# Three waits of TensorE moved by a block, one subtraction and four casts moved to other engines

### What is the reference?

```python
xn = layernorm(x)                       # x: (16, 1024, 256) float32
# attn
Fg  = sigmoid(xn @ W_F);  t = xn @ W_t  # W_t: W_toP plus W_U*W_V summed
lam = sigmoid(Fg @ W_lam);  u = t @ B_mat
s   = scan(s = lam * s + u)             # along the 1024 tokens
h   = (t + s @ C_mat) @ W_fromP
# ffn, both weights ternary times a scale
r   = relu(bitlinear(xn, w_fc) + gate * (xn @ v.T @ fast_b.T @ u.T))
out = x + h + bitlinear(r * r, w_proj)
```

### What does the change do?

`c_product` goes behind `project` in block 7. On VectorE `y_scaled` goes from block 2 to block 1, `norm` from 7 to 6, `xT_low` from 1 to 0 and `guess` from 4 to 3. `fg_low` goes from GpSimd to VectorE. For blocks 0, 1, 3 and 5, `q_h` is no longer a copy of `q_buf` by VectorE: ScalarE squares `r_buf` a second time into it. `decay` on ScalarE goes from between relu and square of block 5 to the front of block 6.

```diff
--- before.py
+++ after.py
@@ -39,7 +39,9 @@
 CH = TOK // P
 UNROLL = 4
 LAG = 2
+ACT_CASTS = (0, 1, 3, 5)
 QR = 4
+DVE_CASTS = tuple(n for n in range(8) if n not in ACT_CASTS)
 EPS = 1e-5
 NEWTON = 3
 POOL_STEPS = 4 + 4 * NEWTON - 1
@@ -233,7 +235,8 @@
         p_ready = sem("p_ready")
         r_done = sem("r_done")
         q_done = sem("q_done")
-        qh_done = sem("qh_done")
+        qh_dve_done = sem("qh_dve_done")
+        qh_act_done = sem("qh_act_done")
         ql_done = sem("ql_done")
         q_used = sem("q_used")
         y_done = sem("y_done")
@@ -272,6 +275,10 @@
                     tile_steps(turn * UNROLL + k, k)
             for k in range(UNROLL):
                 tile_steps(NT - UNROLL + k, k)
+
+        def casts(i, h, of):
+
+            return at(i, len(of), sum(n <= h for n in of))
 
         def is_tile(i, n):
             return isinstance(i, int) and i == n
@@ -368,12 +375,6 @@
                         ins.then_inc(rstd_done, 1)
                 assert steps[0] == POOL_STEPS
 
-            def fg_low(i):
-
-                pool.wait_ge(fgh_done, at(i, 1, 1))
-                pool.wait_ge(decay_ready, at(i, 1, 0))
-                pool.tensor_tensor(fg_l[:, :], fg[:, :], fg_h[:, :], ALU.subtract).then_inc(fgl_done, 1)
-
             pool.wait_ge(ident_ready, 3)
             moments_of(0)
             pool.wait_ge(split_hi, 3)
@@ -381,12 +382,9 @@
                                (wlam_hl[:, PR:P], wlam_hl[:, 0:PR], wlam_nat[:, :]),
                                (cc_l[:, :], cc_h[:, :], cc_nat[:, :])):
                 pool.tensor_tensor(lo, of, hi, ALU.subtract).then_inc(split_lo, 1)
-            fg_low(0)
             moments_of(1)
 
             def tile_steps(i, k):
-                if not is_tile(i, NT - 1):
-                    fg_low(i + 1)
                 if not (isinstance(i, int) and i + 2 >= NT):
                     moments_of(i + 2)
 
@@ -443,6 +441,9 @@
             def relu(i, h):
                 act.wait_ge(p_ready, at(i, H, h + 1))
                 act.wait_ge(q_done, at(i, H, h - 1))
+                if (h - 2) % H in ACT_CASTS:
+                    act.wait_ge(qh_act_done, casts(i, h - 2, ACT_CASTS) if h >= 2 else at(i, len(ACT_CASTS), 0 if h else
+                                sum(n <= H - 2 for n in ACT_CASTS) - len(ACT_CASTS)))
                 act.activation(r_buf[:, h % 2, :], p_bank[h % 2][:, :], ACT.Relu,
                                scale=s1[:, h:h + 1]).then_inc(r_done, 1)
 
@@ -450,6 +451,9 @@
                 act.wait_ge(r_done, at(i, H, h + 1))
                 act.wait_ge(ql_done, at(i, H, h + 1 - QR))
                 act.activation(q_buf[:, h % QR, :], r_buf[:, h % 2, :], ACT.Square).then_inc(q_done, 1)
+                if h in ACT_CASTS:
+                    act.wait_ge(q_used, at(i, H, h + 1 - QR))
+                    act.activation(q_h[:, h % QR, :], r_buf[:, h % 2, :], ACT.Square).then_inc(qh_act_done, 1)
 
             act.wait_ge(ident_ready, 3)
             act.activation(sigmoid_ahead[:, :], c_half[:, :], ACT.Sigmoid)
@@ -504,26 +508,24 @@
                                    ACT.Copy).then_inc(prep_act, 1)
 
             def tile_steps(i, k):
-                last = is_tile(i, NT - 1)
+                first, last = is_tile(i, 0), is_tile(i, NT - 1)
                 for h in range(H):
-                    if h == 0 and not is_tile(i, 0):
+                    if h == 0 and not first:
                         t_high(i)
+                    if h == 6 and not last:
+                        decay(i + 1)
                     relu(i, h)
-                    if h == 5 and not last:
-                        decay(i + 1)
                     square(i, h)
-                    if is_tile(i, 0) and h == 0:
+                    if first and h == 0:
                         second_layer_out()
                         t_high(0)
-                    if last:
-                        continue
-                    if h == 0:
+                    if h == 0 and not last:
                         xT_high(i + 1, k + 1)
-                    if h == 2:
+                    if h == 2 and not last:
                         gates(i + 1)
-                    if h == 3:
+                    if h == 3 and not last:
                         z_high(i + 1, k + 1)
-                    if h == 4:
+                    if h == 4 and not last:
                         decay_low(i + 1)
 
             run_tiles(act, tile_steps)
@@ -550,6 +552,11 @@
                 dve.wait_ge(var_done, at(i, 1, 1))
                 dve.tensor_scalar(rstd[:, :].bitcast(I32), var_eps[:, :].bitcast(I32), -0.5, RSQRT_BITS,
                                   ALU.mult, ALU.add).then_inc(guess_done, 1)
+
+            def fg_low(i):
+                dve.wait_ge(fgh_done, at(i, 1, 1))
+                dve.wait_ge(decay_ready, at(i, 1, 0))
+                dve.tensor_tensor(fg_l[:, :], fg[:, :], fg_h[:, :], ALU.subtract).then_inc(fgl_done, 1)
 
             def norm(i, k, chunks):
                 dve.wait_ge(rstd_done, at(i, 1, 1))
@@ -598,8 +605,11 @@
             def split_q(i, h):
                 dve.wait_ge(q_done, at(i, H, h + 1))
                 dve.wait_ge(q_used, at(i, H, h + 1 - QR))
-                dve.tensor_copy(q_h[:, h % QR, :], q_buf[:, h % QR, :]).then_inc(qh_done, 1)
-                dve.wait_ge(qh_done, at(i, H, h + 1))
+                if h in ACT_CASTS:
+                    dve.wait_ge(qh_act_done, casts(i, h, ACT_CASTS))
+                else:
+                    dve.tensor_copy(q_h[:, h % QR, :], q_buf[:, h % QR, :]).then_inc(qh_dve_done, 1)
+                    dve.wait_ge(qh_dve_done, casts(i, h, DVE_CASTS))
                 dve.tensor_tensor(q_l[:, h % QR, :], q_buf[:, h % QR, :], q_h[:, h % QR, :],
                                   ALU.subtract).then_inc(ql_done, 1)
 
@@ -689,6 +699,7 @@
                 else:
                     ins = dve.tensor_tensor(low_rep[:, :, cols], low_nat[:, :, :], low_hr[:, :, :], ALU.subtract)
             ins.then_inc(low_ready, 1)
+            fg_low(0)
             z_low(0, 0)
             moments(1, 1)
             scales(s2, s2_half, s2_neg, HID, (abs2_done, KD), s2_ready)
@@ -717,28 +728,30 @@
                                           ).then_inc(wfrom_split, 1)
                         norm(1, 1, range(CH))
                         t_low(0)
-                        continue
-                    if h == 0:
+                    if h == 0 and not first:
                         t_low(i)
-                    if h == 1 and not last:
+                    if h == (1 if first else 0) and not last:
                         xT_low(i + 1, k + 1)
-                    if h == 2 and not is_tile(i, 0):
+                    if h == 1 and not first:
                         y_scaled(i - 1)
                     if h == 2 and two_more:
                         moments(i + 2, k + 2)
-                    if h == 4 and two_more:
+                    if h == 2 and not last:
+                        fg_low(i + 1)
+                    if h == 3 and two_more:
                         guess(i + 2)
                     if h == 4 and not last:
                         z_low(i + 1, k + 1)
                     if h == 5 and not last:
                         decay_sum(i + 1)
-                    if h == 5 and not is_tile(i, 0):
+                    if h == 5 and not first:
                         add_residual(i - 1, k - 1)
                     if h == 6 and not last:
                         scan(i + 1, k + 1)
-                    if h == 7 and two_more:
+                    if h == 6 and two_more:
                         norm(i + 2, k + 2, range(CH))
-                    split_q(i, h)
+                    if not (first and h == 0):
+                        split_q(i, h)
 
             run_tiles(dve, tile_steps)
             y_scaled(NT - 1)
@@ -912,19 +925,16 @@
                     hidden(i, k, h)
                     if first and h == 0:
                         second_layer_weights()
-                    if not last:
-                        if h == 0:
-                            turn_x(i + 1)
-                        if h == 2:
-                            gate_product(i + 1, k + 1)
-                        if h == 3:
-                            uz_product(i + 1, k + 1)
-                        if h == 4:
-                            decay_product(i + 1)
-                        if h == 6:
-                            t_product(i + 1, k + 1)
-                        if h == 7:
-                            c_product(i + 1)
+                    if h == 0 and not last:
+                        turn_x(i + 1)
+                    if h == 2 and not last:
+                        gate_product(i + 1, k + 1)
+                    if h == 3 and not last:
+                        uz_product(i + 1, k + 1)
+                    if h == 4 and not last:
+                        decay_product(i + 1)
+                    if h == 6 and not last:
```

(3 more changed lines are left out.)

### What does the profiler show before the change?

One profiled execution on the slowest core, in us unless ns is written; L12 is line 12 of the kernel. 1 busy time (PEld: TensorE's weight loads), 2 busy tenths in 40 slices (PEclk: granted clock), 3 DMA queues, 4 the chain that ended last, 5 costly groups with the idle time before them and its releaser, 6 DMA issues.

```text
span 832.2 us, 15341 instructions
## 1 busy us (share of the span) xinstructions
PE 802.6 (96%) x4752; PEld 693.0 (83%) x4752; DVE 661.9 (80%) x1232; ACT 490.6 (59%) x808; POOL 244.4 (29%) x753
## 2 busy tenths in 40 slices
PE   2699999999999999999999999999999999999997
PEld 2588888888888888888888888888888888888876
DVE  4868878877887877888887788787788888788774
ACT  3555666565665556566566566555656655655663
POOL 4431223332223333222333322333322233332200
PEclk9989999999999999999999999999999999999999
DMA  8000111101111110111110111111011111011001
GB/s 268 2 1 1 52 51 51 52 3 51 52 51 50 50 30 20 50 50 50 50 50 12 39 50 50 50 50 38 12 50 50 50 50 50 21 31 51 26 26 52
DMA packets 37949, 37.41 MB, mean 45 GB/s; under 512 B 2704, under 2 KB 37280, under 8 KB 37920
## 3 DMA queue, kind: packets, MB, share of 16 engines
q1 hardware_dynamic: 36000, 36.51, 14.1%
q10 hardware_dynamic: 1920, 0.54, 0.4%
HBM read 20.27 MB, written 16.78 MB: 45 GB/s over the span
## 4 chain that ended last, share of the span: by engine, by line
PE 94%; DVE 2%; issue 2%; POOL 1%; ACT 0%; DMA 0%; DVEq 0%
PE bank L826 29%; PE bank L818 28%; PE bank L755 16%; PE bank L819 7%; PE bank L807 6%; PE bank L768 4%; PE bank L797 1%; PE bank L788 1%; PE bank L787 1%; PE bank L798 1%; DVE sign L659 0%; DVE xn L558 0%; PE bank L876 0%; DVE s_row_inv L713 0%; DVE y_sb L609 0%
## 5 line engine op out<-in xcount | busy, mean ns | idle before, releaser
L446 ACT ACTIVATE r_buf<-bank,s 128x512 f32<-128x512 f32 x256 | 176.4, 689 | 293.0 <-PE bank L819 293.0
L826 PE MATMUL bank<-tern,q_h 128*128 128x256 f32 x1024 | 254.6, 283 | 0.8 <-DVE q_l L603 0.8
L826 PE MATMUL bank<-tern,q_l 128*128 128x256 f32 x1024 | 250.8, 279 | 0.0
L601 DVE CAST q_h<-q_buf 128x512 fp32r<-128x512 f32 x256 | 130.3, 509 | 138.2 <-ACT q_buf L452 136.9
L818 PE MATMUL bank<-xT_h,tern 128*128 128x512 f32 x512 | 202.4, 395 | 0.5 <-ACT low_st L495 0.5
L818 PE MATMUL bank<-xT_l,tern 128*128 128x512 f32 x512 | 202.8, 396 | 0.0
L826 PEld LDWEIGHTS bank<-tern,q_h 128*128 128x128 f32 x1024 | 192.6, 188 | 9.8 <-DVE q_l L603 1.0
L826 PEld LDWEIGHTS bank<-tern,q_l 128*128 128x128 f32 x1024 | 192.5, 188 | 8.5
L603 DVE TENSOR_TENSOR q_l<-q_buf,q_h 128x512 fp32r<-128x512 f32 x256 | 179.2, 700 | 8.8
L375 POOL TENSOR_TENSOR fg_l<-fg,fg_h 128x512 fp32r<-128x512 f32 x32 | 41.6, 1301 | 457.0 <-ACT fg_h L426 457.0
L452 ACT ACTIVATE q_buf<-r_buf 128x512 f32<-128x512 f32 x256 | 161.3, 630 | 10.9
(11 more groups left out here) (136 smaller groups left out, 1170.9 us busy)
## 6 DMA issues: line engine op xcount, KB each, us to landing
xbuf<-L_attn_x SPq DMA_DIRECT2D x32, 512.0 KB, 4.5
out<-obuf SPq DMA_DIRECT2D x31, 512.0 KB, 3.2
wfc_nat<-L_ffn_w_fc SPq DMA_DIRECT2D x1, 1024.0 KB, 11.8
wpj_nat<-L_ffn_w_proj SPq DMA_DIRECT2D x1, 1024.0 KB, 9.2
wu_nat<-L_attn_W_U SPq DMA_DIRECT2D x1, 512.0 KB, 8.6
out<-obuf SPq DMA_DIRECT2D x2, 256.0 KB, 2.2
wv_all<-L_attn_W_V ACTq DMA_DIRECT2D x1, 256.0 KB, 5.4
wtop_nat<-L_attn_W_toP ACTq DMA_DIRECT2D x1, 128.0 KB, 6.6
```

The source lines that it names most:

```text
L446: act.activation(r_buf[:, h % 2, :], p_bank[h % 2][:, :], ACT.Relu, scale=s1[:, h:h + 1]).then_inc(r_done, 1)
L601: dve.tensor_copy(q_h[:, h % QR, :], q_buf[:, h % QR, :]).then_inc(qh_done, 1)
L826: ins = pe.matmul(dst, m[:, h % QR, c * P:(c + 1) * P], tern2[:, h, :], start=False, stop=(h == H - 1 and m is q_l), skip_group_check=True)
```

### How long did it take before?

| | |
|---|---|
| time, median of 3 runs | 835.35 us (834.19 to 837.18) |
| the profiled execution: time, span | 834.0 us, 832.2 us |
| TensorE matmuls busy | 802.6 us, 96% |
| VectorE busy | 661.9 us, 80% |
| ScalarE busy | 490.6 us, 59% |
| GpSimd busy | 244.4 us, 29% |
| chain of work that ended last | TensorE 94%, VectorE 2%, issue 2%, GpSimd 1% |
| `q_h` cast on VectorE (L601), mean of 256 | 509 ns |
| `q_l` subtraction on VectorE (L603), mean of 256 | 700 ns |
| `fg_l` subtraction on GpSimd (L375), mean of 32 | 1301 ns |
| relu on ScalarE (L446), mean of 256 | 689 ns |

### What was expected?

TensorE, busy for 96% of the span, was taken to bound the kernel. 835.35 us, less 9 (0.28 us in each of 31 tiles), plus 0.9 in the prologue, gave about 827 us, range 823 to 832.

### Did it help?

The kernel now needs 1.4% less time.

The changed kernel takes 823.34 us (median of 4 runs, 821.45 to 823.67) against 834.77 us (4 runs, 832.15 to 837.18). The ratio is 0.9859, 95% interval 0.9825 to 0.9893: faster by 1.4%, 11.4 us. Its profiled execution took 823.37 us with a span of 821.6 us, where the kernel before had 834.0 and 832.2 us.

What follows compares the result with a forecast made beforehand.

Steps and rivals of the forecast that it cites:

- The wait for y: In each tile the W_fromP product's weight load waits for scaled y; scaling a block sooner removes it, 0.17 us.
- The wait for the scan: size: In each tile the C product's weight load waits for the scan's low part; 0.11 us are lost.
- The wait for the scan: cause: Behind the projection the C product has 8 matmuls, some 0.93 us, more time, so its wait should go.
- The moves of engine: VectorE gives up four casts of 0.51 us a tile, takes one 0.7 us subtraction; frees time off the path.
- The feared side: Blocks 0 and 1: ScalarE's four more squares delay hidden products; 0.5 us a tile costs 16 us, near 843; slower 0.05.
- The prologue: TensorE waits there for fg_low on VectorE, about 0.7 us more, once; first cast on ScalarE may add 0.2 us.

### Why was the prediction right in direction and too small?

**The main cause.** TensorE waited for VectorE at two places in every tile, and both waits are gone: a tile takes 24.207 us where it took 24.511, which is 9.1 us over 30 tiles, and the last tile gives 1.63 us more. That is the 10.6 us by which the span of the profiled execution fell. With the two moves of order alone (C product behind the projection, y scaled in block 1) the kernel took 824.88 us, against 823.34 us for the whole change and 834.77 us before. That TensorE's list bounds the kernel, and that in the loop it breaks at these two places, was read rightly.

**What made the sum too small.** The forecast came to 8.1 us, and the span fell by 10.6. The loop gave 9.1 us where 30 tiles at 0.28 us make 8.4; the last tile gave 1.63 us where 0.28 was counted; the prologue cost 0.2 us where 0.9 was counted. The largest of these misses is the last tile's; the prologue's lies within what differs between runs, as said below.

**The wait for y.** Forecast: 0.17 us a tile in 31 tiles. With y scaled a block sooner and nothing else, the kernel took 828.90 us, and the loop became 0.152 us a tile shorter. The size per tile was about right. What failed is the step that counted all tiles alike: the last tile has no next tile, hence no gate product in its block 2 behind which y can be scaled, and there the wait was 1.39 us longer than a plain step. Its row was in the waits of the kernel before, one wait of 1.2 us, and the sum left it out. With y scaled a block sooner and nothing else, this last tile became 1.46 us shorter. Forecast too: y ready over 2 us ahead of its reader. In the changed kernel the first of the two instructions that scale y ended 1.27 us ahead of the W_fromP product in the loop and 0.27 us ahead in the last tile; that was less, and still enough.

**The wait for the scan: size.** Forecast: 0.11 us a tile, read from one tile. This term was sized too small. The wait differs from tile to tile; the mean of the loop is 0.147 us. A loss that is multiplied by 31 wants the mean of all its occurrences.

**The wait for the scan: cause.** Forecast: it goes because the C product gets the projection's 0.93 us. That is enough by itself: with this move alone the kernel took 831.12 us, 3.6 us less. But it is not needed: with the C product put back ahead of the projection and the rest of the change kept, the kernel took 824.11 us, and a tile 24.203 us. The rest of the change had already brought the scan's low part from 0.221 us after the start of the last hidden matmul of block 7 to 0.117 us before it. The prediction named the freed VectorE time only as a help. Of these 0.338 us, 0.214 are the casts: without them, and with the C product still ahead, the end was 0.097 us after the start. For the other 0.124 us the timelines point at `decay` behind block 5's square: in the kernel before, VectorE's cast for block 5 starts 0.03 us after that square ends, and in the kernel without the casts, where `decay` stands behind the square, the square ends 0.52 us sooner after the start of the residual, and the scan starts 0.11 us sooner after it. No run moved `decay` alone, so that stays argued.

**The moves of engine.** Forecast: they free time off the path. Alone, with every order as before, they cost: 838.30 us against 834.88, ratio 1.0039 (1.0024 to 1.0054). With `decay` still ahead of block 5's squares, the second square made VectorE wait 0.63 us right ahead of the scan. Together with all the changes of order except the C product's they removed the wait for the scan, which the C product's move removes as well. That it is `decay`'s new place that they need is read from the timelines; no run shows it by itself.

**The feared side.** ScalarE falling behind by four squares a tile, so that hidden products wait for the relu, did not occur: ScalarE's busy time rose from 490.6 to 555.6 us, and the changed kernel's trace has no wait of a hidden product for the relu in the loop.

**The prologue.** Forecast: 0.9 us more. The first W_fromP matmul came at 52.00 us before and 52.20 us after. This can't be judged: three kernels with the same prologue as before (the C product moved alone, y moved alone, and both) had it at 50.6, 53.6 and 50.2 us. In the changed kernel's trace the low part of fg takes 0.68 us in VectorE's prologue. The half clock (1.2 GHz of 2.4) also fell differently: from 40 to 50 us of the span the granted clock was 0.54 before and 0.83 after, with TensorE busy 8.1 and 6.4 us there. Which of this is due to the change stays open.

### What carries over to other kernels?

Read a repeated wait by the distances between starts of the engine that is bound, as a mean over all occurrences, and cost the first and last turn of the loop by itself: there the work that covers a wait may be missing. Before a wait is credited to one edit of several, undo that edit alone; two edits can each be enough, and then neither is worth its stand-alone gain on top of the other. A step moved to an engine with spare time still has to come ahead of whatever its reader doesn't need there.

### What did the runs show of the hardware?

A second square on ScalarE cost hardly any latency in place of a cast on VectorE. Where one follows the other, it starts 0.534 us after it (mean of 128 in the kernel with the moves of engine and every order as before), though each lasts about 0.62 us. From the start of block 1's relu to that of y's scaling, which stands behind `q_l`, it was 2.60 us there on average over the tiles, against 2.59 us in the kernel before. That fits y's wait, which hardly grew in the loop.

A VectorE cast was held up behind a GpSimd subtraction. In the kernel before, GpSimd's low part of fg (L375) ran from 420.90 to 422.20 us, and the cast of block 2 that began meanwhile took 1.11 us where the casts outside such a subtraction take 0.43:

```profile
420.90 1.30 POOL L375 TENSOR_TENSOR fg_l<-fg,fg_h 128x512 fp32r<-128x512 f32 x1 [14.62 <-ACT fg_h L426]
```

```profile
421.38 1.11 DVE L601 CAST q_h<-q_buf 128x512 fp32r<-128x512 f32 x1
```

With the subtraction on VectorE (694 ns on average there) the casts' mean fell from 509 to 425 ns. The Trainium skill, on its page "SBUF — State Buffer", section "Who interferes with whom", says of a VectorE instruction in a mode that uses the pair of ports it shares with GpSimd that whoever issues first has the pair for the whole instruction and the other "fully blocks". The trace agrees in the main: in 29 of 32 tiles a cast began 0.30 to 0.48 us after the subtraction did, and in all of them it ended 0.28 us after the subtraction ended, whenever it had begun. A cast of 0.43 us that waits for the recorded end would end 0.43 us after it; spans on GpSimd are rough. This stood in block 2, off the path, and no gain of this case is put down to it.
